# Two chained graph-attention layers on one core: raw rows' low parts on VectorE, shifts four pairs ahead at the change of layers

## What was changed

The low part of the raw rows (16 operations of 128 x 510) is made on VectorE at the end of its step instead of on GpSimd, and ScalarE makes the high part a little earlier in its step. The shifts of the last block of layer 0 are done in 12 steps instead of 16 (four of them take two pairs), the maximum of the part EARLY is joined and broadcast four steps earlier, and its first six pairs are shifted from step STEPS - 6 on instead of STEPS - 2 on; the next six follow from STEPS + 4, as before. The edge rows of the last block are weighed at STEPS - 4 and STEPS - 1 instead of STEPS - 3 and STEPS - 2. The last 512 keys of layer 1 are transposed at the head of step STEPS + 6 instead of after the product of step STEPS + 5, and the queries of its third block are made at STEPS + 8 instead of STEPS + 10. The store of the split rows waits for the columns that GpSimd sets.

```diff
 def shift_steps():
-    for b in range(2 * BLOCKS):
+    for b in (*range(BLOCKS), *range(BLOCKS + 1, 2 * BLOCKS)):
...
+    for n in range(6):
+        steps[STEPS - 6 + n] = (STEPS + n,)
+        steps[STEPS + 4 + n] = (STEPS + 6 + n,)
+    for n in range(STEPS + PAIRS - LATE):
+        steps[LATE - 2 + n] = (LATE + n,)
     return steps
-DOUBLE = {2 * BLOCKS - 2: (3, 6), 2 * BLOCKS - 1: (1, 3)}
+DOUBLE = {BLOCKS - 1: (0, 2, 7, 10), 2 * BLOCKS - 2: (3, 6), 2 * BLOCKS - 1: (1, 3)}
...
 def keys_at(step):
-    return {STEPS - 17: (1, 5), STEPS - 3: (1, 6), STEPS + 5: (1, 7)}.get(step)
+    return {STEPS - 17: (1, 5), STEPS - 3: (1, 6), STEPS + 6: (1, 7)}.get(step)
...
 def queries_at(step):
-    if step == STEPS - 10:
-        return BLOCKS + 1
-    return b if b and b != BLOCKS + 1 else None
+    if step in (STEPS - 10, STEPS + 8):
+        return BLOCKS + 1 + (step > STEPS)
+    return b if b and b not in (BLOCKS + 1, BLOCKS + 2) else None
...
 def joined_at(step):          # broadcast_at likewise, at STEPS - 6
+    if step == STEPS - 7:
+        return EARLY
...
             def store_split(g):
                 sp.wait_ge(rows_lo, i + 1)
+                if g < STEPS + RING:
+                    sp.wait_ge(ring_columns, 2 * i + 2)
...
-            def split_low(g):                       # GpSimd
-                pool.wait_ge(rows_hi, g - STEPS + 1)
-                rows = ring_rows(g)
-                nc.gpsimd.tensor_tensor(rows[:, :, 1, 0:D - 1], f32(rows)[:, :, 1, 0:D - 1], f32(rows)[:, :, 0, 0:D - 1], ALU.subtract
-                                        ).then_inc(rows_lo, 1)
+            def split_low(g):                       # VectorE, last in its step
+                dve.wait_ge(rows_hi, g - STEPS + 1)
+                rows = ring_rows(g)
+                low(rows[:, :, 1, 0:D - 1], f32(rows)[:, :, 1, 0:D - 1], rows[:, :, 0, 0:D - 1]).then_inc(rows_lo, 1)
...
                 elif STEPS <= t < TOTAL - 2:        # TensorE
+                    if t == STEPS + 6:
+                        key_products(1, BLOCKS - 1)
                     turned_product(t)
...
-                if t in (STEPS - 3, STEPS - 2):     # VectorE
-                    weigh_ahead(BLOCKS - 1, t - (STEPS - 3))
+                if t in (STEPS - 4, STEPS - 1):
+                    weigh_ahead(BLOCKS - 1, t // (STEPS - 1))
```

More of the change, by code:

```diff
@@ L184, in joined_at @@
         return PARTS - 1
-    return s if s != PARTS - 1 else None
+    if step == STEPS - 7:
+        return EARLY
+    return s if s not in (EARLY, PARTS - 1) else None
 def broadcast_at(step):
@@ L192, in broadcast_at @@
         return PARTS - 1
-    return s if s != PARTS - 1 else None
+    if step == STEPS - 6:
+        return EARLY
+    return s if s not in (EARLY, PARTS - 1) else None
 class Banks:
@@ L730, in step @@
                     set_ring_columns(t + 2)
-                if STEPS <= t + 2 < STEPS + PAIRS:
-                    split_low(t + 2)
                 if t == STEPS + 3:
@@ L984, in step @@
                     max_broadcast(broadcast_at(t))
-                if keys_at(t):
+                if keys_at(t) and t < STEPS:
                     key_products(*keys_at(t))
@@ L1180, in step @@
                     norm(b)
+                if STEPS <= t + 2 < STEPS + PAIRS:
+                    split_high(t + 2)
                 if t == STEPS + 4:
@@ L1189, in step @@
                     turned_high(EARLY)
-                if STEPS <= t + 2 < STEPS + PAIRS:
-                    split_high(t + 2)
             act.wait_ge(setup_mm, 2)
@@ L1580, in step @@
                         epilogue(b, e)
+                if STEPS <= t + 2 < STEPS + PAIRS:
+                    split_low(t + 2)
             dve.wait_ge(setup_mm, 1)
```

## The computation

```
N, D = 4096, 256                     # adj: 4096 x 4096 booleans with a full diagonal
# layer 0
s  = (masked_x @ Wlq) @ (x @ Wlk).T / 16,  where(adj, s, -1e9)
gs, es = one global and one own score of each row (from mean(x) and from masked_x)
p  = softmax over [s, gs, es];  res = p_s @ (x @ Wlv + blv) + p_g * gV + p_e * eV
x1 = layernorm(x + maximum(res, masked_x))
# layer 1
s  = (x1 @ Wq.T) @ (x1 @ Wk.T).T,  where(adj.T, s, -1e30)
y  = layernorm(x1 + softmax(s) @ (x1 @ Wv.T))
```

## The kernel as it stood

| | value |
|---|---|
| time, median of three runs | 1648.24 us |
| the profiled execution's own time | 1651.23 us |
| its span in the trace | 1648.6 us |
| PE (TensorE matmul) busy | 1616.9 us, 98% of the span |
| DVE (VectorE) busy | 1245.6 us, 76% |
| ACT (ScalarE) busy | 894.3 us, 54% |
| POOL (GpSimd) busy | 709.8 us, 43% |
| busy in 900 to 908 us | PE 8.00 of 8 us, DVE 7.97, ACT 3.66, POOL 1.82 |
| busy in 908 to 916 us | PE 5.87, DVE 8.00, ACT 7.94, POOL 8.00 |

### Profiler output for the unedited kernel

The page is one execution under the profiler, slowest core; times in us unless marked ns, Lnnn a source line. Parts: engine busy times, 40 slices in busy tenths (PEclk is TensorE's granted clock), DMA queues, the critical chain, the costliest instruction groups (busy, mean ns, idle before and its releaser), DMA issues.

```text
span 1648.6 us, 23016 instructions
## 1 busy us (share of the span) xinstructions
PE 1616.9 (98%) x8884; PEld 1389.9 (84%) x8884; DVE 1245.6 (76%) x1673; ACT 894.3 (54%) x992; POOL 709.8 (43%) x341
## 2 busy tenths in 40 slices
PE   8999999999999999999999889999999999999997
PEld 7889999998999989988889678788888888888876
DVE  6776687787878778797787987868677676867873
ACT  4335555655555565555645565555555555555654
POOL 5004344344444434434343754434444443444566
PEclk9999999999999999999999999999999999999999
DMA  9445444555444555544443444343434334343344
GB/s 264 140 144 147 134 129 135 140 148 149 141 122 135 154 139 147 160 144 142 142 144 125 147 147 147 108 130 108 136 114 126 123 111 129 106 139 111 122 153 141
DMA packets 181899, 227.60 MB, mean 138 GB/s; under 512 B 75040, under 2 KB 142496, under 8 KB 181792
## 3 DMA queue, kind: packets, MB, share of 16 engines
q1 hardware_dynamic: 181792, 226.15, 45.4%
HBM read 178.90 MB, written 30.44 MB: 127 GB/s over the span
## 4 chain that ended last, share of the span: by engine, by line
PE 90%; DVE 5%; issue 2%; ACT 1%; DMA 1%; POOL 0%; POOLq 0%; DVEq 0%; ACTq 0%
PE ps_s L761 47%; PE ps_acc L933 20%; PE ps_acc L909 7%; PE ps_acc L911 7%; PE ps_acc L910 7%; DVE run L1295 1%; PE ps_s L786 1%; DVE slots L1279 1%; DMA adj<-in_adj_dram 1%; DVE slots L1331 1%; PE ps_s L892 0%; PE ps_s L898 0%; DMA vring<-rows_kept 0%; DVE keys_lo L1224 0%; DVE accs L1408 0%
## 5 line engine op out<-in xcount | busy, mean ns | idle before, releaser
L684 POOL TENSOR_TENSOR probs_lo<-slots,probs_hi 128x1024 fp32r<-128x1024 f32 x256 | 633.7, 2477 | 904.3 <-ACT probs_hi L1045 904.1
L761 PE MATMUL ps_s<-q_split,keys_hi 128*128 128x512 f32 x2048 | 647.2, 397 | 10.2 <-DVE q_split L1224 3.4
L1117 ACT ACTIVATE slots<-slots 128x1024 f32<-128x1024 f32 x256 | 271.6, 1061 | 587.4 <-DVE slots L1331 587.3
L1279 DVE TENSOR_TENSOR slots<-ps_s,mask 128x512 f32<-128x512 f32 x512 | 347.2, 687 | 215.8 <-PE ps_s L761 212.4
L761 PEld LDWEIGHTS ps_s<-q_split,keys_hi 128*128 128x128 f32 x2048 | 373.1, 189 | 92.3 <-DVE q_split L1224 10.3
L761 PE MATMUL ps_s<-q_split,keys_lo 128*128 128x512 f32 x1024 | 404.7, 395 | 0.0
L933 PE MATMUL ps_acc<-probs_hi,vring 128*128 128x512 f32 x1024 | 322.0, 396 | 5.0 <-POOL vring L690 3.8
L1331 DVE TENSOR_TENSOR slots<-slots,ps_s 128x1024 f32<-128x1024 f32 x256 | 309.2, 1211 | 8.2 <-PE ps_s L898 7.5
L1295 DVE TENSOR_TENSOR run<-run,slots 128x1024 f32<-128x1024 f32 x220 | 308.1, 1400 | 0.8
L909 PE MATMUL ps_acc<-vring,probs_hi 128*128 128x258 f32 x1024 | 291.0, 284 | 0.6 <-ACT accs L1045 0.6
L911 PE MATMUL ps_acc<-vring,probs_lo 128*128 128x258 f32 x1024 | 290.0, 283 | 0.0
(11 more groups left out here) (148 smaller groups left out, 896.2 us busy)
## 6 DMA issues: line engine op xcount, KB each, us to landing
vring<-v_kept SPq DMA_DIRECT2D x128, 514.0 KB, 3.4
vring<-rows_kept SPq DMA_DIRECT2D x112, 512.0 KB, 3.4
adj<-in_adj_dram SPq DMA_DIRECT2D x64, 256.0 KB, 3.8
v_kept<-vring SPq DMA_DIRECT2D x16, 514.0 KB, 3.7
rows_max<-in_L_gnn_masked_x_dram SPq DMA_DIRECT2D x16, 512.0 KB, 6.0
rows_kept<-vring SPq DMA_DIRECT2D x16, 512.0 KB, 3.7
xslab<-in_x_dram SPq DMA_DIRECT2D x8, 512.0 KB, 8.1
e_kept<-ebuf SPq DMA_DIRECT2D x8, 512.0 KB, 3.8
```

The lines of the kernel that those rows point to most:

```text
L684: nc.gpsimd.tensor_tensor(probs_lo[:, SLOT[g]], pair_slot(g), f32(probs_hi[:, g % RING]), ALU.subtract).then_inc(p_lo, 1)
L761: last = nc.tensor.matmul(dst, lhs(i, h), rhs(j, h), start=n == 0, stop=n == len(terms) - 1)
L1117: nc.scalar.activation(pair_slot(g), pair_slot(g), ACT.Exp).then_inc(exped, 1)
L1279: nc.vector.tensor_tensor(slots[:, SLOT[g], par * QB:(par + 1) * QB], bank(n), mask[:, place % 2, par], ALU.add).then_inc(bank_done, 1)
```

## Timing with the edit

The kernel now needs 0.54% more time.

The kernel after takes 1657.96 us (median of five runs, 1655.66 to 1658.71) against 1649.32 us of the kernel before measured beside it: ratio 1.0054, 95% interval 1.0039 to 1.0069. It became slower by 0.5%, where a gain of 0.6% had been forecast.

The account below looks back on a forecast made before the run. TensorE, busy 98% of the span, was taken as the bound: 8 us from fewer waits at the change of layers plus 2 us of regained clock made 10 us, so 1638.5 us, with a range of 1632 to 1647 us.

Parts of the forecast that it names:

- TensorE bounds the kernel, and only its idle time and lost clock at the change of layers can change: Whole span: TensorE is busy 98%; around the change of layers 11.8 us of waits and about 3.2 us of clock are gainable.
- The shifts ahead and the new places of keys and queries save about 8 us, and 2 us of clock: Change of layers: 2.7 + 2.2 + 3.1 us of waits, 2 of 3.8 us, less 2 us new; clock gives 2 us.
- the whole 2.2 us for slots: TensorE's wait for slots at the change of layers: said to shrink to a third, yet counted in full as 2.2 us.
- the waits for the normed rows and for the rows' low part: TensorE at the change of layers: the 2.7 us for normed rows should go, the 3.8 us for low parts shrink to a third.
- the third block's queries: TensorE's wait of 3.1 us at the change of layers: two steps more of lead should hide it.
- The last keys, with one product only to hide behind, cost 2 us: Layer 1's last keys: their low part has only one product to hide behind, so 2 us of new waits.
- Sixteen low parts add an estimated 10 us to VectorE: VectorE over 100 us: 16 operations of 510 elements, each about half of 1.21 us, add an estimated 10 us.
- With less work on GpSimd the stretching of VectorE's other operations shrinks by as much: VectorE: a 1.21 us operation takes up to 2.35 us while GpSimd runs; that stretching should shrink by as much as was added.
- It ends slower if VectorE falls further behind, near 1655 us, with the products waiting for the low parts: Layer 1's first sixteen products each wait for their low part: about 1655 us; slower by over 0.3% had chance 0.05.

## Afterwards

### Why the prediction was wrong

The kernel was slower by 0.5% (1657.96 against 1649.32 us) where 1638.5 us had been forecast. **The main cause: the low part of the raw rows, moved to VectorE, had to wait there for ScalarE, and in half of its 16 steps it started just when GpSimd had begun an operation that reads SBUF, and was held until that one ended.** With the low parts put back on GpSimd, and the rest of the change kept, the kernel took 1637.4 us, so the move cost 20.6 us; made alone on the kernel before, it cost 21.6 us. On VectorE the 16 operations, of 0.65 us each undisturbed, took 25.8 us of busy time and 12.3 us of waiting. With GpSimd made to start behind VectorE's operation, and no other edit, the kernel took 1640.97 us; with ScalarE making the rows' high part ahead of the exponentials it took 1635.52 us.

Point by point:

- *TensorE bounds the kernel, and only its idle time and lost clock at the change of layers can change.* Right. Its waits there went from 11.8 to 16.4 us, and the same matmuls took 5.3 us longer, with a mean granted clock of 0.93 instead of 0.97 over the 120 us in question.
- *The shifts ahead and the new places of keys and queries save about 8 us, and 2 us of clock.* Right, once they stand alone: with the low parts left on GpSimd the kernel took 1637.4 us, 11.7 us under the kernel before. Between 880 and 1060 us TensorE then waited 4.7 us instead of 13.0 us (the 11.8 us and one wait of 1.2 us that both have), and its matmuls became 3.6 us shorter. The sum counted the whole 2.2 us for slots, though the text had that wait shrink to a third; it fell to 1.1 us. In the changed kernel the waits for the normed rows and for the rows' low part did go, but the third block's queries still cost 2.3 us: ScalarE made their high part at 974.16 us, behind an exponential that had waited for VectorE's shift until 972.11 us. It was 0.4 to 1.3 us in the two kernels where VectorE's low parts were early or not there.
- *The last keys, with one product only to hide behind, cost 2 us.* Too dear: no wait for their low part shows. What their transposes met was the bank, held for 3.8 us by the late mask addition.
- *Sixteen low parts add an estimated 10 us to VectorE.* This is the step that failed, together with the next: the ten were set off against less stretching, so the move stood in the sum at nothing, and it cost 20.6 us. The estimate took the operation at half of an undisturbed one (0.6 us, which it is: the shortest took 0.65 us), and left out two terms. In nine of the 16 steps it waited for ScalarE, 12.3 us in sum; in nearly all of them ScalarE had the exponential and the high part of the probabilities ahead of it. And eight of the 16 took 2.4 to 2.5 us behind GpSimd's operation. The sum was 38.1 us, not 10 us.
- *With less work on GpSimd the stretching of VectorE's other operations shrinks by as much.* Wrong as well. The running maximum took 1.56 us in the mean over 895 to 1030 us both before and after. Before, its 14 operations were stretched by an estimated 4.8 us in all (14 x 1.56 against 14 x 1.21), so this operation alone could not have made up for ten. GpSimd's operations that stayed, 2.4 us for the low part of the probabilities, stretched other work as well: two additions on the last rows of layer 0 took 3.45 and 3.27 us, where before the change it was 1.22 and 3.45 us.
- *It ends slower if VectorE falls further behind, near 1655 us, with the products waiting for the low parts.* This was given the smallest chance. The time was near, but not the way: no product waited for a low part. VectorE works in the order of its program, so the mask addition behind a held operation came late, and TensorE waited 13.4 us for it: 9.2 us behind held low parts, 3.9 us behind the two stretched additions on the last rows.

On this the Trainium skill, page "SBUF — State Buffer", section "Who interferes with whom", states that VectorE and GpSimd share a port pair, that a VectorE instruction with two SBUF inputs contends with a GpSimd instruction that reads SBUF, that the pair is an exclusive lock, and that issue order decides who blocks. The traces agree: in the changed kernel the subtraction with both inputs in SBUF began at 942.31 us, 0.47 us behind an operation of 2.42 us on GpSimd, and took 2.50 instead of 0.65 us. In the kernel where GpSimd was made to start second, the mask addition and the shift, with one input in PSUM, kept 0.64 and 1.21 us beside the same operation of GpSimd.

What stays open: the waiting and the stretching were not priced apart. With GpSimd second the low parts took 14.9 us less and the kernel 17.0 us less, but the two additions on the last rows also took 4.3 us less. With ScalarE's order changed, busy time and waiting of the low parts fell by 23.3 us and the kernel's time by 22.4 us, and the two additions took 2.2 us less. By the traces of these two kernels TensorE's idle time was 11.0 and 14.4 us shorter than in the changed kernel, and the same matmuls took 7.0 and 9.4 us less, at a mean granted clock of 0.99 and 1.00 instead of 0.93 between 900 and 1020 us. Nor was the move with the better order tried on the old places, so it isn't known what the move in that order is worth by itself: with the new places the two engines differ by 1.9 us (1635.52 and 1637.4 us), and the intervals of their ratios overlap.

### What to carry to other kernels

When work is moved to an engine that others wait for, price it with three terms: the undisturbed duration, the wait for its input at that place in the engine's order, and what holds it once it starts. Look in the timeline at what the operation's producer releases just before it: here one engine's two results in a row released GpSimd first and VectorE half a microsecond later, which made them meet in half of the steps. Changing the order of the producer, or letting the other engine start second beside work on PSUM, was worth 17 to 22 us without taking any work away.

### What the runs showed of the hardware that had not been expected

- A short operation of VectorE with both inputs in SBUF lost 1.85 us (2.50 instead of 0.65 us) when it started just behind GpSimd's, more than twice its own length; started first, the same 16 took 0.65 to 0.69 us, and GpSimd's mean was 2.46 us beside 2.59 us in the kernel after.
- The lost clock cost more than the added idle time: matmuls 5.3 us longer beside 2.9 us more idle time in the whole span, or beside 4.6 us at the change of layers. The four stretches of 8 us with a granted clock of 0.64 to 0.80 each hold the end of a wait of 2.3 to 3.9 us.
